# A transformer layer on eight cores: fewer warming products, one block centred by ScalarE, weight splits moved between engines

### What is the reference?

```
x = x + layernorm(attention(layernorm(x)))
x = x + layernorm(ffn(layernorm(x)))

attention: q = h @ Wq.T (32 heads of 16), k = h @ Wk.T, v = h @ Wv.T (8 heads of 16), rope on q and k,
           causal softmax(q k / 4) v, then @ Wo.T
ffn:       xf = h / 128; gate = xf @ w_gate.T; up = xf @ w_up.T      (1376 wide)
           inter = trunc(clip(silu(gate) * up * 128, -128, 127))
           down = inter @ w_down.T; out = trunc(clip(down * 128, -128, 127))
layernorm: (x - mean) / sqrt(var + 1e-5)
```

### What was edited?

Eleven warming products instead of seventeen run ahead of x0, then four (three before) ahead of x1 and one (none before) ahead of x2. K is projected for blocks 0 and 1 together, ahead of the transposes of x2. Block 2 is centred by ScalarE as mean minus x, and the sign is put right as ScalarE copies its transposes. The casts of gu03 and gu10 on ScalarE move behind the first transposed maxima and the first exponentials. VectorE splits wd1 no longer between the maxima and the reciprocal of half 0: ScalarE casts wd1 and wd2 behind silu of chunks 0 and 1, and VectorE subtracts behind its own work on those chunks. ScalarE takes one of the two copies of the transposed half 0. Both half-0 products of the output projection and two warming products stand ahead of the second half's transposes.

```diff
@@ -76,7 +76,8 @@
 GU_BANK, QT2_BANK, WARM_BANK = ((2, 3), (4, 5)), (7, 0), 7
 
 
-WARM_LOAD, WARM_NORM = (17, 3, 0, 0), 10
+WARM_LOAD, WARM_NORM = (11, 4, 1, 0), 10
+NEGATED = 2
 
 PRODUCTS = [(0, 0), (0, 1), (1, 0), (1, 1), (0, 2), (0, 3), (1, 2), (1, 3), (2, 0), (2, 1), (2, 2), (2, 3)]
 T_AFTER = 3
@@ -91,15 +92,16 @@
         ATTENTION += [("SM", j, i, u) if u < NPAIR * PU else ("S", j, i)]
         ATTENTION += [("V", 0, i)] * (j == 2 and i < TB) + [("T", j + 1)] * (i == T_AFTER)
 ATTENTION += [("S", 3, i) for i in range(3)] + [("O", 0), ("S", 3, 3), ("V", 1, 0), ("S", 3, 4), ("S", 3, 5)]
-ATTENTION += [("V", 1, 1), ("V", 1, 2), ("V", 1, 3), ("OT", 0), ("O", 1), ("W", 0, 0), ("OT", 1), ("W", 0, 1)]
+ATTENTION += [("V", 1, 1), ("V", 1, 2), ("V", 1, 3), ("OT", 0), ("O", 1), ("W", 0, 0), ("W", 0, 1), ("X", 2), ("OT", 1)]
 
 
 GU_EARLY, GU_LATE = [[f"gu{c}{k}" for c in cs for k in range(KD)] for cs in ((0, 1), (2, 3))]
 GU_MID = GU_LATE[0:2]
+WD_ALONG = ("wd1", "wd2")
 WD_SPLIT = [f"wd{i}" for i in range(len(WD_CUT) - 1)]
 
-BETWEEN = {(0, 1): "gu11", (1, 1): "gu12", (2, 0): "gu13"}
-SCALAR = [("T", 0)]
+BETWEEN = {(0, 1): "gu10", (0, 5): "gu11", (1, 1): "gu12", (2, 0): "gu13"}
+SCALAR = [("T", 0), ("H", "gu03")]
 for j in range(NPAIR):
     for i in range(SU):
         SCALAR += [("E", j, i)] + ([("H", BETWEEN[j, i])] if (j, i) in BETWEEN else [])
@@ -212,7 +214,7 @@
         eps_ready = sem("eps_ready")
         dve_step = sem("dve_step")
         var_ready, sd_ready = sem("var_ready"), sem("sd_ready")
-        xn_ready, xt_psum = sem("xn_ready"), sem("xt_psum")
+        xn_ready, xt_psum = [sem(f"xn_ready{t}") for t in range(TB)], sem("xt_psum")
         xt_copied = [sem(f"xt_copied{t}") for t in range(TB)]
         k_psum, q_psum, v_psum, v_copied = sem("k_psum"), sem("q_psum"), sem("v_psum"), sem("v_copied")
         first_rstd = sem("first_rstd")
@@ -336,7 +338,8 @@
             pool.tensor_copy(identb[:, :], identf).then_inc(masks_ready, 1)
             pool.tensor_copy(maskb[:, :], tab[:, T_MASK:T_END]).then_inc(masks_ready, 1)
 
-            pool.wait_ge(xn_ready, TB)
+            for t in range(TB):
+                pool.wait_ge(xn_ready[t], 1)
             pool.wait_ge(kt_zeroed, 1)
             pool.wait_ge(masks_ready, 2)
             for n, (rows, value) in enumerate(((slice(MROW, MROW + MROWS), 1.0), (slice(MROW, MROW + 2), 0.0))):
@@ -369,7 +372,13 @@
 
             def copy_xT(t):
                 act.wait_ge(xt_psum, t + 1)
-                act.activation(xT[:, :, t * P:(t + 1) * P], blocks(t), ACT.Copy).then_inc(xt_copied[t], 1)
+                act.activation(xT[:, :, t * P:(t + 1) * P], blocks(t), ACT.Copy,
+                               scale=-1.0 if t == NEGATED else 1.0).then_inc(xt_copied[t], 1)
+
+            def negated_block(t):
+
+                act.wait_ge(var_ready, t + 1)
+                act.activation(x[:, t, :], x[:, t, :], ACT.Identity, scale=-1.0, bias=mv[:, t, 0:1]).then_inc(xn_ready[t], 1)
 
             def high_stacked(u):
 
@@ -409,6 +418,8 @@
             act.preload_act_table(ACT.Sqrt)
             act.wait_ge(eps_ready, 1)
             for t in range(TB):
+                if t == NEGATED:
+                    negated_block(t)
                 root(t)
                 copy_xT(t)
             high_stacked(0)
@@ -425,19 +436,17 @@
             high("gu01")
             high("gu02")
             copy_qT(2)
-            high("gu03")
             act.wait_ge(v_psum, 1)
             act.wait_ge(first_rstd, 1)
             for t in range(TB):
                 act.activation(vone[:, t, :, 0:HD], ps[:, V_BANK, t * P:(t + 1) * P].rearrange("p (g d) -> p g d", d=HD),
                                ACT.Copy, scale=rstd[:, t:t + 1]).then_inc(v_copied, 1)
             copy_qT(3)
-            high("gu10")
-
-            def copy_oT():
-                act.wait_ge(ot_psum, 2)
-                dst, src = oT_parts(1, 0)
-                act.activation(dst, src, ACT.Copy).then_inc(ot_copied[1], 1)
+
+            def copy_oT(half):
+                act.wait_ge(ot_psum, half + 1)
+                dst, src = oT_parts(half, 0)
+                act.activation(dst, src, ACT.Copy).then_inc(ot_copied[half], 1)
 
             for step in SCALAR:
                 if step[0] == "H":
@@ -459,9 +468,10 @@
                     act.wait_ge(pv_psum, TB * (half + 1))
                     act.activation(pv_sb[half][:, :], bank(PV_BANK), ACT.Copy).then_inc(pv_copied, 1)
 
+            copy_oT(0)
             for name in GU_LATE[2:KD]:
                 high(name)
-            copy_oT()
+            copy_oT(1)
             act.preload_act_table(ACT.Sqrt)
             for name in GU_LATE[KD:KD + 2]:
                 high(name)
@@ -491,6 +501,8 @@
                                scale=gate_scale[:, 0:1]).then_inc(silu_done, 1)
                 if c >= 1:
                     copy_qT2(c - 1)
+                if c < len(WD_ALONG):
+                    high(WD_ALONG[c])
             act.preload_act_table(ACT.Sqrt)
             copy_qT2(len(CHUNKS) - 1)
             for i, cols in enumerate(WIDE):
@@ -532,7 +544,7 @@
 
             def centred_block(t):
                 dve.wait_ge(var_ready, t + 1)
-                dve.tensor_scalar(x[:, t, :], x[:, t, :], mv[:, t, 0:1], None, ALU.subtract).then_inc(xn_ready, 1)
+                dve.tensor_scalar(x[:, t, :], x[:, t, :], mv[:, t, 0:1], None, ALU.subtract).then_inc(xn_ready[t], 1)
 
             def scaled_tables(cols, shape, factor, signal, after):
 
@@ -580,7 +592,8 @@
             zeroed = step(dve.memset(kT[SLOT:P, :, 0, :].bitcast(F32), 0.0))
             for t in range(TB):
                 aggregate(t, 1, load_stats(t))
-                centred_block(t)
+                if t != NEGATED:
+                    centred_block(t)
             dve.wait_ge(sd_ready, TB)
             dve.reciprocal(rstd[:, 0:TB], sd[:, 0:TB]).then_inc(first_rstd, 1)
             scaled_tables(slice(T_COSK, T_COSQ), [P, 2, TB, HD], rstd[:, 0:TB], first_rstd, 1)
@@ -632,10 +645,8 @@
             for name in GU_MID:
                 split(name)
             for half in range(2):
-                for name in (("wd0", "wd1"), ("wd3",))[half]:
-                    split(name)
+                split(("wd0", "wd3")[half])
                 if half:
-                    copy_oT(0, 0)
                     copy_oT(0, 1)
                 t4 = bank(O_BANK[half]).rearrange("p (b e d) -> p b e d", b=TB, d=2 * HD)
                 dve.wait_ge(pvt_psum, half + 1)
@@ -706,8 +717,8 @@
                     dve.wait_ge(dve_step, after)
                     dve.tensor_copy(q_int[:, CH0[c] + cols.start:CH0[c] + cols.stop],
                                     f["q"][:, cols]).then_inc(interq_ready, 1)
-                if c == 0:
-                    split("wd2")
+                if c < len(WD_ALONG):
+                    low(WD_ALONG[c])
 
             for i, cols in enumerate(WIDE):
                 dve.wait_ge(down_psum, i + 1)
@@ -792,7 +803,7 @@
                 keep_warm(WARM_LOAD[t])
                 if t == 0:
                     pe.wait_ge(eye_loaded, 16)
-                pe.wait_ge(xn_ready, t + 1)
+                pe.wait_ge(xn_ready[t], 1)
                 transposes(t, [x[:, t, k * P:(k + 1) * P] for k in range(KD)], xt_psum)
 
             pe.wait_ge(warm_ready, 1)
@@ -800,8 +811,8 @@
             transpose_x(1)
             pe.wait_ge(wk_loaded, 16)
             k_projection(0)
+            k_projection(1)
             transpose_x(2)
-            k_projection(1)
             transpose_x(3)
             k_projection(2)
             k_projection(3)
@@ -946,6 +957,8 @@
                     o_transposes(step[1])
                 elif step[0] == "W":
                     output(*step[1:])
+                elif step[0] == "X":
+                    keep_warm(step[1])
                 else:
                     half = step[1]
```

### Where does the old version spend its time?

How to read it: one execution, slowest core, us unless ns; L and a number is a source line. 1 busy time by engine, 2 the same in 40 slices (tenths; PEclk the granted TensorE clock), 3 DMA queues, 4 the chain that set the end, 5 groups by cost and what they waited for, 6 DMA issues and landing times.

```text
span 94.3 us, 1481 instructions; the slowest of 8 cores (90.9 to 94.3 us)
## 1 busy us (share of the span) xinstructions
PE 81.3 (86%) x529; PEld 61.9 (66%) x529; DVE 71.6 (76%) x169; ACT 48.4 (51%) x90; POOL 27.9 (30%) x43
## 2 busy tenths in 40 slices
PE   4999999998999599999999439997999999997300
PEld 1336898997785476734644337763999999997200
DVE  4761989977769588999999991449999997361790
ACT  5003545439999699985883801912682222263310
POOL 7902099300538989999200000000000000000000
PEclk9999999999999999999999965589999999999996
DMA  2989999998999999960000000000000000000003
GB/s 54 242 219 296 341 301 335 318 356 287 354 344 341 338 358 306 357 246 0 0 0 0 0 0 0 7 0 0 0 0 0 0 0 7 0 0 0 0 0 115
DMA packets 2599, 13.02 MB, mean 138 GB/s; under 512 B 288, under 2 KB 800, under 8 KB 1696
## 3 DMA queue, kind: packets, MB, share of 16 engines
q1 hardware_dynamic: 2448, 12.80, 42.4%
q10 hardware_dynamic: 144, 0.13, 0.4%
HBM read 12.66 MB, written 0.26 MB: 137 GB/s over the span
## 4 chain that ended last, share of the span: by engine, by line
PE 53%; DVE 24%; ACT 9%; DMA 7%; issue 2%; SPq 2%; DVEq 0%
PE ps L978 16%; PE ps L746 9%; DMA x<-x 7%; PE ps L908 7%; PE ps L994 6%; DVE wdl L620 5%; ACT guh L391 4%; PE ps L868 3%; DVE wdh L624 3%; PE ps L838 2%; DVE gul L620 2%; ACT qT L405 2%; PE ps L741 2%; DVE guh_mid L624 2%; PE ps L773 2%
## 5 line engine op out<-in xcount | busy, mean ns | idle before, releaser
L360 POOL TENSOR_TENSOR gul<-gu_raw,guh 128x256 fp32r<-128x256 f32 x24 | 17.9, 779 | 10.1 <-ACT guh L391 9.2
L603 DVE TENSOR_REDUCE mx<-ps 128x1 f32<-128x512 f32 (+3 forms) x24 | 13.3, 596 | 3.4 <-PE ps L846 3.3
L455 ACT ACTIVATE probs<-ps 128x384 f32<-128x384 f32 (+1 forms) x24 | 11.4, 532 | 3.3 <-PE ps L874 3.1
L868 PE MATMUL ps<-qT,kT 128*128 128x256 f32 (+2 forms) x32 | 10.9, 393 | 1.1 <-ACT qT L449 1.1
L789 PE MATMUL ps<-warm 128*128 128x512 bf16 x30 | 9.8, 494 | 1.3 <-POOL warm L325 1.3
L838 PE MATMUL ps<-kT,qT 128*128 128x512 f32 (+2 forms) x24 | 9.0, 396 | 0.3 <-ACT qT L405 0.2
L868 PEld LDWEIGHTS ps<-qT,kT 128*128 128x128 f32 x32 | 5.4, 190 | 4.5 <-ACT probs L455 2.3
L789 PEld LDWEIGHTS ps<-warm 128*128 128x128 bf16 x30 | 3.6, 122 | 6.5 <-issue 3.8
L908 PE MATMUL ps<-wo_raw,oT 128*128 128x256 f32 x16 | 6.5, 576 | 1.5 <-DVE oT L630 1.5
L978 PE MATMUL ps<-gul,x2h 128*128 128x384 f32 (+2 forms) x32 | 7.6, 319 | 0.0
L391 ACT ACTIVATE guh<-gu_raw 128x768 fp32r<-128x768 f32 x8 | 6.7, 843 | 0.0
(11 more groups left out here) (114 smaller groups left out, 185.3 us busy)
## 6 DMA issues: line engine op xcount, KB each, us to landing
gu_raw<-gu SPq DMA_DIRECT2D x2, 1536.0 KB, 16.2
wd_raw<-wd SPq DMA_DIRECT2D x1, 2816.0 KB, 15.9
gu_raw<-gu SPq DMA_DIRECT2D x1, 1408.0 KB, 24.3
x<-x SPq DMA_DIRECT2D x4, 256.0 KB, 4.7
wq<-wq SPq DMA_DIRECT2D x1, 1024.0 KB, 9.5
wo_raw<-wo SPq DMA_DIRECT2D x1, 1024.0 KB, 20.4
gu_raw<-gu SPq DMA_DIRECT2D x1, 1024.0 KB, 27.4
wk<-wk SPq DMA_DIRECT2D x1, 256.0 KB, 5.8
```

What stands on the lines that cost most here:

```text
L360: ins = pool.tensor_tensor(lo[:, cols], raw[:, cols], hi[:, cols], ALU.subtract)
L455: act.activation(probs[half][:, 2 * pair + e, o:end], ps[:, S_BANK[n % len(S_BANK)], 0:end - o], ACT.Exp, scale=float(SCALE)).then_inc(exp ...
L603: dve.tensor_reduce(mx[j][:, qb, heads[0]:heads[-1] + 1], bank(max_bank(u))[:, 0:(qb + 1) * P * len(heads)].rearrange("p (e n) -> p e n", ...
L868: pe.matmul(dst, kT[:, j, e, kb * P:(kb + 1) * P], src, start=(kb < TB - 1), stop=False, skip_group_check=True)
```

### What were the times without the change?

| | |
|---|---|
| time, median of 3 runs | 95.72 us (94.42 to 95.76) |
| profiled execution, its time | 96.21 us |
| its span, slowest core (core 3) | 94.3 us |
| spans of the eight cores | 90.9, 91.3, 91.1, 94.3, 91.2, 91.6, 90.9, 92.5 us |
| granted TensorE clock, mean, core 0 / core 3 | 0.981 / 0.954 |
| busy on core 3: PE, PEld, DVE, ACT, POOL | 81.3, 61.9, 71.6, 48.4, 27.9 us |

### Faster or slower?

Run time went down by 4.7%.

The changed kernel takes 90.97 us (median of 4 runs, 90.81 to 91.19); the kernel before, in the same comparison, 95.38 us (94.42 to 95.76). The ratio is 0.9526, with a 95% interval of 0.9471 to 0.9582: faster by 4.7%. A program on eight cores has a slower state in some of its executions, and ratios compare the fast runs alone while medians take in all, so a ratio need not be the quotient of the medians beside it. The time lies inside the predicted range and 0.8 us under the predicted 91.8 us.

The account below looks back on a forecast made before the run. VectorE was taken to bound the kernel where the change acts most, then TensorE. 95.7 us less 1.8 (split, ScalarE's copy, half-0 projections) less 2.1 (clock) gave 91.8 us, range 90.2 to 94.2.

Parts of the forecast that it names:

- VectorE bounds the stretch up to the output projection: From 42 to 55.6 us core 3's waits run through VectorE; moving wd1's split takes some 2.7 us off it.
- TensorE binds then, and 1.8 us are left: After the last product with V, ended at 51.8 us: split, ScalarE's copy and half-0 projections together gain 1.8 us.
- Both half-0 products ahead of the second half fill the wait and are a gain: Output projection: both half-0 projections fill the wait for half 1, counted within the gain of 1.8 us.
- The clock is worth 2.1 us to the slowest core: Output projection: with a shorter TensorE wait, 2.1 of the 2.76 us lost to the lower clock return.
- ScalarE's two casts are worth nothing, for ScalarE was busy 8.47 of 9 us where they went: Gate/up casts moved off ScalarE ahead of the first exponentials, into a nearly full stretch: counted as nothing.
- The front is worth nothing: ScalarE centring block 2, K of blocks 0 and 1 together: block 3 gains a few tenths, block 2 loses as much.
- The later splits fit beside the gate/up products: Gate/up stage: the splits moved there have room beside its products; no cost was counted.
- The way to a slower kernel, a clock that stays low after fewer warming products: Start: TensorE idles before the identity lands, clock low through the first projections, near 97.8 us; chance of slower 0.04.

### Why the prediction held, and where its steps missed

The main cause of the gain: the split of the down weights' second group (wd1) no longer stands on VectorE between the maxima and the reciprocal of half 0. That let the output projection start about 2.3 us earlier on every core, and it took away waits on TensorE in which the granted clock had fallen on some cores. With the splits of wd1 and wd2 moved and nothing else, the kernel before went from 95.30 to 92.32 us; with these splits alone put back, the changed kernel went from 90.97 to 96.06 us. In both of these kernels the last store of the output landed some 1 to 1.5 us late, far behind this stretch, so the split's worth lies near 4 us by either (an estimate from those times: 92.32 less some 1.4 us is 4.4 below the kernel before, 96.06 less some 1 us is 4.1 above the changed one). The stages say the same: 2.3 us of earlier start, and 1.5 to 2.0 us of clock.

The rest of the change adds up to about nothing. By the same estimate the kernel with the moved splits alone would take 90.9 us, as the changed one does: what the casts (0.58 us) and ScalarE's copy (0.28 us) give, the new order of the projection takes (from the first projection to the last statistics 5.38 us, against 4.43 with the old order and the full clock).

- *VectorE bounds the stretch up to the output projection.* Right. The time from the end of the products with V to the first projection fell from 3.80 to 1.21 us. The moved split alone gave 2.31 us of it (1.49 us were left). The other 0.28 us fall to the copy given to ScalarE by elimination: with the old order, the two casts or the front put back it stayed at 1.21 us.
- *TensorE binds then, and 1.8 us are left.* The size held, but by luck, as a sum of two errors (and 1.8 us was one figure for three parts, without terms). The start came 2.6 us earlier, more than counted; the projection then took 0.95 us longer than before on a core with the full clock, 0.73 us of it by the new order. That leaves 1.64 us.
- *Both half-0 products ahead of the second half fill the wait and are a gain.* Wrong. With the old order put back, which also takes out the two warming products, the kernel took 90.43 us against 90.97. On the slowest core of the changed kernel VectorE had the second half ready at 53.3 us while TensorE was still at half 0's products until 53.9 and then at the warming products; the transposes started 2.16 us after the first projection instead of 1.39.
- *The clock is worth 2.1 us to the slowest core.* Right, and shown without the rest of the change: six products of a zero tile in TensorE's wait, and nothing else, brought the kernel before from 95.30 to 93.26 us (2.0 us by these medians, some 1.5 by the ratio, 0.9841), with all eight spans between 90.3 and 91.3 us instead of 90.9 to 94.3. The trace of the kernel before shows where it fell. TensorE waited 1.31 us for VectorE ahead of the transposes of half 0 and 1.49 us ahead of the projection on core 3; the clock went from 1.00 to 0.50 at some 55.0 us, inside the second wait and not after it as the prediction had it, and sixteen passes with the transposes between them took 7.16 us instead of 4.40. On cores 5 and 7 it fell in the same wait and rose sooner. Core 0 had waits of 1.36 and 1.49 us and kept 1.00. The Trainium skill (TensorE: Matmul & The Clock Gate, "What's actually happening") says that the gate has two levels, set by how busy TensorE has been of late, and that the point at which it changes level varies from run to run. The trace agrees in the two levels, 1.00 and 0.50; what made cores with the same waits differ is not shown here.
- *ScalarE's two casts are worth nothing, for ScalarE was busy 8.47 of 9 us where they went.* Wrong. With them put back the kernel took 91.55 us, 0.58 more than the changed one. Ahead of the first exponentials ScalarE did have idle time, 0.77 us on core 4 with the casts put back and 0.78 us on core 3 of the kernel before (up to 32.35 us), waiting for the first scores, which the casts themselves had made late; the prediction's window, from 32 to 41 us, cut through it. One of the two casts went into that gap, and the end of the maxima came 0.58 us sooner after the first maximum product.
- *The front is worth nothing.* Not refuted: with the old warming products, the old order of K and block 2 centred by VectorE again, the changed kernel took 91.15 us, 0.18 more. That lies inside the range of the changed kernel's own runs (90.81 to 91.19), so a worth of up to 0.2 us is neither shown nor ruled out.
- *The later splits fit beside the gate/up products.* Right: the stretch from the last statistics of the projection to the first cut of the down product took 24.82 us before and 24.81 us after.
- *The way to a slower kernel, a clock that stays low after fewer warming products.* It did not happen: the windows from 0 to 16 us show a clock of 1.00 on all cores of the changed kernel, and on its core 4 the sixteen passes of K took 2.01 us after an idle time of 0.79 us. The 97.8 us named for it was given without a sum.

The forecast was 0.8 us too slow. It took 3.9 us off 95.7; measured are 4.4 us off 95.38, so 0.3 us of the 0.8 lie in the kernel before, which came out that much faster in the comparison, and 0.5 in the change. The 0.58 us of the casts, counted as nothing, account for these. The order that was counted as a gain and is a loss was made up by an earlier start than counted.

### What carries over to other kernels?

Work that only has to be done by a later stage should not stand in the queue of the engine that ends the current stage; look at what the last engine does ahead of the step that the others wait for, and give it to a stage where another engine binds. Where the slowest core sets the time and the spans of the cores differ by some us, look at the granted clock by core in the windows in and behind TensorE's waits. Filling a wait with empty products shows what the clock is worth; here it cost nothing, as the first projection came 3.80 us after the end of the products with V with them and without. An order that fills one wait can delay the step that the next wait hangs on; try it alone. And when a part tried alone leaves a rest that its stage does not explain, look at the last store too, before the rest is put down to the other parts.

### What was not expected of the hardware?

The last store of the output, issued by ScalarE, landed 1.8 to 2.2 us after its issue in six of the eight kernels, on all cores; in the kernel before with the splits moved alone it took 2.8 to 3.6 us, and in the changed kernel with the splits put back 2.6 to 3.6 us. Neither edit touches the store, and the other half of the output, issued by SyncE, took 1.7 to 1.9 us in both. It lengthens their spans by some 1 to 1.5 us.

The traces show what goes with it. On all eight cores of both late kernels one 8 KB packet of another queue, of the kind that the profile names instruction (q14), lies in the tail of the store. On core 6 of the kernel with the splits moved alone it ran from 88.18 to 89.17 us, and the store's last two packets (queue q10) came only then. The DMA queues of that core from 88.1 to 89.3 us:

```profile
q14 instruction: 1, 0.01, 5.2%
q10 hardware_dynamic: 2, 0.00, 0.3%
```

In the other six kernels that packet was done by some 0.5 us after the store's issue or began 3.2 us or more after it, and the store's last packet was done within 1.5 us of its issue. That the one holds up the other is read from this order, on 16 cores against 48; it was not tried by a run of its own, and why the packet falls at another time in these two kernels stays open.
